# Macaron block (feed-forward, linear attention, feed-forward): identity products ahead of three products of the last steps, and the last gate, sum and store in two halves

## The diff under test

Ahead of the second feed-forward part's R of step 29, K of step 30 and T of step 31, TensorE runs 9, 8 and 5 products of the 128 x 128 identity with itself, into the bank that the product after them overwrites. For that, the wait for the bank to be free comes ahead of the wait for the operand in T, K and R, of all steps and both feed-forward parts. In step 31, V is written in two halves to two banks, each with its own signal; VectorE gates each half, then adds it to x2 (GpSimd's x3_sum of that step is gone), and each half is stored by a DMA of its own.

```diff
--- before.py
+++ after.py
@@ -148,6 +148,7 @@
         psV = bank_V[:, :].rearrange("q (p d) -> q p d", p=2)
         psK = bank_K[:, :].rearrange("q (c n) -> q c n", c=CI)
         psT1, psT2, psTA = by_half(bank_T[:, :]), by_half(bank_T[:, :]), by_half(bank_T[:, :])
+        psVlast = psV[:, 0, :], bank_A0[:, 0:D]
         psQ = bank_R[:, :].rearrange("q (g t) -> q g t", g=G)
         psKV = bank_A0[:, 0:4 * KV].rearrange("q (p n) -> q p n", p=2)
         psKT = bank_A1[:, 0:P]
@@ -172,6 +173,7 @@
             "den", "rden", "o", "oTp", "oT", "wp", "y", "ystats", "ymv", "yveps", "yrstd", "z", "x2")}
         v_out, v_placed = [sem("v_out0"), sem("v_out1")], [sem("v_placed0"), sem("v_placed1")]
         mu_ready = sem("mu_ready")
+        last_vp, last_t1, last_x3 = sem("last_vp"), sem("last_t1"), sem("last_x3")
 
         EARLY = 8
         x_first = [sem(f"x_first{k}") for k in range(EARLY)]
@@ -273,6 +275,11 @@
                 sp_eng.wait_ge(f2.s["y"], upto(k))
                 sp_eng.dma_start(out_dram[k // NT, k % NT], x3[:, q]).then_inc(stored[q], 16)
 
+            def store_last(q):
+                for p in range(2):
+                    sp_eng.wait_ge(last_x3, p + 1)
+                    sp_eng.dma_start(out_dram[LAST // NT, LAST % NT][:, p], x3[:, q, p]).then_inc(stored[q], 16)
+
             def place_v(k, q):
 
                 sp_eng.wait_ge(A["vaug"], upto(k))
@@ -300,7 +307,9 @@
                     load_next(i - LOAD, (i - LOAD) % 2)
                 if 0 <= i - PLACE <= LAST:
                     place_v(i - PLACE, (i - PLACE) % 2)
-                if 0 <= i - STORE <= LAST:
+                if i - STORE == LAST:
+                    store_last(LAST % 2)
+                elif 0 <= i - STORE <= LAST:
                     store(i - STORE, (i - STORE) % 2)
 
             AFTER = STORE + STORE % 2
@@ -314,7 +323,7 @@
             for i in range(STEPS, STEPS + STORE):
                 iteration(i)
             for u in range(2):
-                sp_eng.wait_ge(stored[u], 16 * (STEPS // 2))
+                sp_eng.wait_ge(stored[u], 16 * (STEPS // 2 + (1 if u == LAST % 2 else 0)))
 
 
         @block.tensor
@@ -326,6 +335,11 @@
                 for _ in range(n):
                     mm(out, weights, moving, start=True, stop=True, skip_group_check=True)
 
+
+            def idle_at(k, steps, out, n):
+
+                if isinstance(k, int) and k in steps:
+                    idle_products(out, ident[:], ident[:], n)
 
             pe.wait_ge(consts, 1)
             idle_products(bank_K[:, 0:P], ident[:], ident[:], 8)
@@ -448,14 +462,18 @@
 
 
             def ffn_T(k, q, f, ps, left, d):
+                left(k + d)
+                if f is f2:
+                    idle_at(k, (LAST,), bank_T[:, 0:P], 5)
                 pe.wait_ge(f.s["h"], upto(k))
+                transposes(ps, f.h, f.s["hTp"])
+
+            def ffn_K(k, q, f, left, d):
+
                 left(k + d)
-                transposes(ps, f.h, f.s["hTp"])
-
-            def ffn_K(k, q, f, left, d):
-
+                if f is f2:
+                    idle_at(k, (LAST - 1,), bank_K[:, 0:P], 8)
                 pe.wait_ge(f.s["xk"], upto(k))
-                left(k + d)
                 if f is f1 and isinstance(k, int) and k == 0:
                     pe.wait_ge(w_ready, 1)
                 for co in range(CI):
@@ -465,8 +483,10 @@
 
             def ffn_R(k, q, f, left, d):
 
+                left(k + d)
+                if f is f2:
+                    idle_at(k, (LAST - 2,), bank_R[:, 0:P], 9)
                 pe.wait_ge(f.s["xr"], upto(k))
-                left(k + d)
                 if f is f1 and isinstance(k, int) and k == 0:
                     pe.wait_ge(w_ready, 2)
                 for p in range(2):
@@ -479,9 +499,14 @@
                 left(k + d)
                 if f is f1 and isinstance(k, int) and k == 0:
                     pe.wait_ge(wv_ready, 1)
+                is_last = f is f2 and isinstance(k, int) and k == LAST
                 for p in range(2):
-                    last = products(psV[:, p, :], lambda ci: f.ka[:, q, ci, p, :], lambda ci: wvT[:, ci, :])
-                last.then_inc(f.s["vp"], 1)
+                    last = products(psVlast[p] if is_last else psV[:, p, :],
+                                    lambda ci: f.ka[:, q, ci, p, :], lambda ci: wvT[:, ci, :])
+                    if is_last:
+                        last.then_inc(last_vp, 1)
+                    elif p == 1:
+                        last.then_inc(f.s["vp"], 1)
 
             def attn_T(k, q, left, d):
                 pe.wait_ge(A["h"], upto(k))
@@ -1166,6 +1191,18 @@
                 v.scalar_tensor_tensor(out=f.t1[:], in0=f.th[:], scalar=1.0, in1=psV, op0=ALU.add,
                                        op1=ALU.mult).then_inc(f.s["t1"], 1)
 
+            def last_gate_and_sum(q):
+
+                dve.wait_ge(f2.s["th"], upto(LAST))
+                dve.wait_ge(f2.s["y"], upto(LAST - 1))
+                dve.wait_ge(stored[q], 16 * (LAST // 2))
+                for p in range(2):
+                    dve.wait_ge(last_vp, p + 1)
+                    v.scalar_tensor_tensor(out=f2.t1[:, p], in0=f2.th[:, p], scalar=1.0, in1=psVlast[p], op0=ALU.add,
+                                           op1=ALU.mult).then_inc(last_t1, 1)
+                    dve.wait_ge(last_t1, p + 1)
+                    v.tensor_tensor(x3[:, q, p], x2[:, q, p], f2.t1[:, p], ALU.add).then_inc(last_x3, 1)
+
             def k_bias(k, q):
                 dve.wait_ge(A["kvp"], upto(k))
                 if has(k - 1):
@@ -1462,7 +1499,7 @@
                 mix(31, 1, f2, psT2, "xk", 0, muk, "kp")
                 gate(30, 0, f2)
                 mix(31, 1, f2, psT2, "xr", 1, mur, "rp")
-                gate(31, 1, f2)
+                last_gate_and_sum(1)
 
             run(dve, fill, body, drain)
 
@@ -1680,7 +1717,6 @@
                 y_factors(31, 1)
                 x2_factors(31, 1)
                 x3_sum(30, 0)
-                x3_sum(31, 1)
 
             run(pool, fill, body, drain)
```

## The computation

```python
def ffn(x, W_r, W_k, W_v, mu_r, mu_k):
    x_prev = concatenate([zeros((B, 1, C)), x[:, :-1, :]], axis=1)
    xr = mu_r * x + (1.0 - mu_r) * x_prev
    xk = mu_k * x + (1.0 - mu_k) * x_prev
    r = sigmoid(einsum('btc,dc->btd', xr, W_r))
    k = einsum('btc,dc->btd', xk, W_k)
    return r * einsum('btc,dc->btd', square(relu(k)), W_v)

x = x + 0.5 * ffn(layernorm(x), ...)
x = x + attention(layernorm(x), ...)      # causal linear attention, layer norm of its own
x = x + 0.5 * ffn(layernorm(x), ...)
```

## Where the time went without the edit

| | before |
|---|---|
| time, median of 3 (lowest to highest) | 692.3 us (691.27 to 694.22) |
| the profiled execution's own time | 688.78 us |
| its span | 687.0 us |
| PE busy | 663.3 us (97%) |
| DVE / ACT / POOL busy | 497.1 / 438.0 / 376.9 us |
| PE busy in the stretch 100 to 600 us | 498.46 of 500.00 us |
| granted TensorE clock in each of nine stretches that tile 100 to 683 us | 1.00 |
| store of a step (256 KB), issue to landing | 2.1 us |

### One profiled run, no edit

How to read it: one execution, slowest core, us unless ns; L and a number is a source line. 1 busy time by engine, 2 the same in 40 slices (tenths; PEclk the granted TensorE clock), 3 DMA queues, 4 the chain that set the end, 5 groups by cost and what they waited for, 6 DMA issues and landing times.

```text
span 687.0 us, 28645 instructions
## 1 busy us (share of the span) xinstructions
PE 663.3 (97%) x11095; PEld 578.9 (84%) x11095; DVE 497.1 (72%) x1455; ACT 438.0 (64%) x1121; POOL 376.9 (55%) x705
## 2 busy tenths in 40 slices
PE   8799999999999999999999999999999999999975
PEld 6588788878888888888888888888888888888754
DVE  4657776777777777777777787778777777767772
ACT  4566756657666666667676766767676666655523
POOL 4835445565556566555556555656655555655432
PEclk9999999999999999999999999999999999999999
DMA  6110001101111101111100111110111111001200
GB/s 176 59 17 10 11 10 42 28 21 37 37 38 38 23 20 36 36 38 38 38 13 30 36 36 38 38 34 12 36 36 36 38 38 24 20 20 22 58 16 31
DMA packets 64665, 23.56 MB, mean 34 GB/s; under 512 B 46576, under 2 KB 64624, under 8 KB 64624
## 3 DMA queue, kind: packets, MB, share of 16 engines
q1 hardware_dynamic: 63920, 22.83, 13.6%
q10 hardware_dynamic: 704, 0.16, 0.1%
HBM read 12.36 MB, written 10.62 MB: 33 GB/s over the span
## 4 chain that ended last, share of the span: by engine, by line
PE 93%; DVE 2%; POOL 1%; issue 1%; ACT 1%; DMA 1%; SPq 0%; POOLq 0%; DVEq 0%; ACTq 0%
PE bank_K L376 16%; PE bank_R L376 16%; PE bank_V L376 15%; PE bank_R L512 8%; PE bank_B L376 8%; PE bank_T L445 7%; PE bank_B L551 5%; PE bank_A L545 5%; PE bank_A L376 4%; PE bank_B L580 4%; PE bank_K L529 2%; PE bank_B L445 2%; ACT f_w L835 1%; DMA wr_raw<-in_L_ffn_W_r_dram 1%; PE bank_A L519 1%
## 5 line engine op out<-in xcount | busy, mean ns | idle before, releaser
L835 ACT ACTIVATE f_w<-bank_T,omuk 128x256 f32<-128x256 f32 x128 | 53.7, 471 | 119.5 <-PE bank_T L445 119.5
L376 PE MATMUL bank_K<-f_xk,wkT 128*128 128x256 f32 x512 | 121.8, 381 | 3.9 <-DVE f_xk L1156 3.9
L376 PE MATMUL bank_R<-wrT,f_xr 128*128 128x256 f32 x512 | 121.5, 380 | 2.8 <-DVE f_xr L1156 2.7
L376 PE MATMUL bank_V<-wvT,f_ka 128*128 128x256 f32 x512 | 121.6, 380 | 0.0
L1555 POOL TENSOR_TENSOR x<-x_in,f_t 128x512 f32<-128x512 f32 x32 | 40.8, 1274 | 133.6 <-DVE f_t L1166 133.6
L376 PEld LDWEIGHTS bank_R<-wrT,f_xr 128*128 128x128 f32 x512 | 94.8, 190 | 15.4 <-DVE f_xr L1156 3.3
L376 PEld LDWEIGHTS bank_K<-f_xk,wkT 128*128 128x128 f32 x512 | 92.6, 190 | 17.8 <-DVE f_xk L1156 5.3
L376 PEld LDWEIGHTS bank_V<-wvT,f_ka 128*128 128x128 f32 x512 | 92.7, 190 | 11.0 <-issue 0.7
L1156 DVE SCALAR_TENSOR_TENSOR f_xk<-bank_T,muk,f_w 128x256 f32<-128x256 f32 x128 | 55.9, 478 | 24.8 <-ACT f_w L835 23.4
L1166 DVE SCALAR_TENSOR_TENSOR f_t<-f_th,bank_V 128x512 f32<-128x512 f32 x64 | 43.7, 683 | 32.2 <-ACT f_th L862 13.3
L1561 POOL TENSOR_TENSOR x<-x,f_t 128x512 f32<-128x512 f32 x32 | 40.8, 1276 | 40.7 <-DVE f_t L1166 40.7
(11 more groups left out here) (124 smaller groups left out, 1359.6 us busy)
## 6 DMA issues: line engine op xcount, KB each, us to landing
x_in<-in_L_attn_x_dram SPq DMA_DIRECT2D x32, 256.0 KB, 2.8
out_dram<-x SPq DMA_DIRECT2D x32, 256.0 KB, 2.1
v_scratch<-vaug SPq DMA_DIRECT2D x64, 34.0 KB
vbd<-v_scratch SPq DMA_DIRECT2D x128, 16.0 KB, 2.2
wk_raw<-in_L_ffn_W_k_dram SPq DMA_DIRECT2D x1, 256.0 KB, 3.8
wr_raw<-in_L_ffn_W_r_dram SPq DMA_DIRECT2D x1, 256.0 KB, 4.3
wv_raw<-in_L_ffn_W_v_dram SPq DMA_DIRECT2D x1, 256.0 KB, 4.6
wq_raw<-in_L_attn_Wq_dram SPq DMA_DIRECT2D x1, 256.0 KB, 3.0
```

The lines of the kernel that those rows point to most:

```text
L376: last = mm(out_of, lhs_of(ci), rhs_of(ci), start=ci == 0, stop=ci == CI - 1)
L835: last = activation(f.w[:, i, ci, :, 1:], ps[:, ci], ACT.Identity, scale=omu[:, ci:ci + 1])
```

## Expected

TensorE was taken to bound the loop (busy 498.46 of 500 us), operand waits and a serial tail the last 20 us. About 1.4 us off the tail, with neutral identity products, gave 690.8 us, range 688.9 to 692.8.

## Timing with the edit

Change in run time: -0.6%.

| | before | after |
|---|---|---|
| time, median of 20 (lowest to highest) | 693.75 us (691.27 to 695.49) | 688.96 us (686.55 to 692.37) |
| ratio, 95% interval | | 0.994 (0.9925 to 0.9956) |
| the profiled execution's own time | 688.78 us | 691.84 us |
| its span, mean granted clock | 687.0 us, 0.998 | 690.1 us, 0.995 |

The change makes the kernel faster by 0.6%, about 4.2 us by the ratio (3.1 to 5.2 us). The two profiled executions say the opposite: the one after is the longer by 3 us. Its time lies within the 20 timed ones of its kernel, but the profiled execution of before (688.78 us) is shorter than every one of the 20 timed ones of before. What it lacked, stretches at half clock among TensorE's last products, turns out to be the reason for a large part of the gain.

What follows compares the result with a forecast made beforehand.

Steps and rivals of the forecast that it cites:

- The tail: End of step 31 (V, gate, sum, store): gate and sum 1.1 us earlier, store 0.2 to 0.4 us less, together about 1.4 us.
- the identity products are neutral: Waits before R, K, T of the last steps: no gain, since the clock was granted at 1.00 up to 683 us.
- The clue: Timed median 3.5 us above the profiled execution: if clock is lost in the last waits, a few us could return; no sign seen.
- The gain beyond 0.5%: Whole kernel: the outcome faster by over 0.5%, given a chance of 0.12.
- The price of an identity product: Last waits: from four transposes in 0.66 us, 9, 8 and 5 products need at most about 1.5, 1.3 and 0.8 us.
- The way to slower: T, K, R of all steps: reversed waits exposing 0.04 us for each of 6 x 32 add 7.7 us, giving 698.6 us; not expected.

## Afterwards

### Why the prediction had the direction right and the gain too small

The change makes the kernel 0.6% faster (688.96 against 693.75 us, ratio 0.994, 0.9925 to 0.9956). The ratio stands for 4.2 us (3.1 to 5.2); 1.5 us were forecast (690.8 us against 692.3). Two causes are shown. The shorter tail gives 1.6 us and was forecast. The identity products keep TensorE's clock up through the last steps and were not: two kernels that differ by them alone took 690.54 us with them and 692.47 us without. That 688.96 us lies within the forecast range of 688.9 to 692.8 us, by 0.06 us, is luck. The effect that brought it there had been put at nothing, and the range stood around a time of before from three executions, 692.3 us, where twenty gave 693.75.

**The tail was right.** The prediction had the end as a serial chain (V, gate, sum, store), shortened by 1.1 us of VectorE and GpSimd work and 0.2 to 0.4 us of store, 1.4 us in all. Measured, the span ends 3.1 us after V instead of 4.7 us: 1.6 us. The store of 128 KB lands in 1.7 us where that of 256 KB takes 2.1 us, so half the bytes take off only 0.4 us (stores in the changed kernel: number, size, median us from issue to landing):

```profile
out_dram<-x SPq DMA_DIRECT2D x31, 256.0 KB, 2.1
...
out_dram<-x SPq DMA_DIRECT2D x2, 128.0 KB, 1.7
```

The Trainium skill ("DMA: Bandwidth & Descriptors", section "Anatomy of one DMA — SWDGE (gpsimd) path") puts most of a short transfer's time down to a part that does not grow with the bytes; the two durations here agree, though on a queue of another kind.

**That the identity products are neutral was wrong, and it was the step that failed.** They were said to be able to pay only by the clock, and the clock had been granted at 1.00 in every stretch up to 683 us of the trace. That trace held for one execution, and not for a typical one. Of 29 other executions of the same kernel 17 have a mean granted clock of 0.993 or less, of another 20 it is 13, and its profiled one had 0.998. With V, gate, sum and store in halves alone, and thus the waits as before, a profile shows what such executions can go through: TensorE waits 2.7 us for the operand of R of step 29 and 2.4 us for that of K of step 30, and with each wait comes a stretch of 3.4 us at 1.2 instead of 2.4 GHz. K's eight products take 3.62 us instead of 1.99. The two stretches cost 1.6 and 1.4 us. With the identity products in the waits TensorE stands idle for at most 0.9 us at a time there, and two profiles with all three sets show no half clock among the last products.

The mean clock of an execution does not say where clock was lost, and it counts half clock after the last product too, which costs nothing. So only kernels with the same tail are compared. With the old tail, none of 12 executions with the identity products has a mean clock of 0.993 or less, and 7 of 12 without them, the order of waits being the same. With the new tail it is none of 20 with them and 5 of 12 without them, where the order differs as well. The identity products and the new order of waits together, with the old tail, make the kernel faster by 0.53% (ratio 0.9947, 0.9928 to 0.9966).

The Trainium skill ("TensorE: Matmul & The Clock Gate", section "What's actually happening") has TensorE's clock set to one of two rates by how busy the engine has lately been, as judged at moments that are not tied to the kernel's start. The traces agree: only the rates 1.0 and 0.5 occur. The same wait of R was followed by half clock in one kernel's profile (2.69 us of wait, with the halves alone) and not in others (2.69 us in the kernel before, 2.78 us with identity products ahead of K alone).

**The clue was in the prediction, and was weighed too low.** It noted that the timed executions lay 3.5 us above the profiled one and that lost clock in the waits would then give a few us back, and set this aside as a thing without a sign. The distance was the sign: all 20 timed executions of before, the three known then among them, were slower than the profiled one, by 2.49 us at least, and the 49 timed later by 1.45 us at least. K of step 31 at 1.99 us, which it gave as evidence of an unharmed clock, stands behind a wait of only 0.84 us; R of step 29 and K of step 30, behind the long waits, also took 1.99 us in that one execution. The gain beyond 0.5% that came was given a chance of only 0.12.

**The price of an identity product was too low.** It was taken from the transposes, four in 0.66 us, which gave at most 1.5, 1.3 and 0.8 us for the three sets. They took 2.17, 1.95 and 1.28 us, 0.24 to 0.26 us each. The trace holds two matmul records for each identity product and one for each transpose of the same size. They still fit into waits of 2.7, 2.4 and 1.9 us, and from R of step 29 to K of step 30 it is 13.06 us with and without them.

**The way to slower did not come.** The reversed order of waits was given 7.7 us if it exposed an issue in every step. With the new order of waits alone the kernel took 692.47 us, 0.9986 of before (0.9963 to 1.0009), and its trace keeps its distance to the kernel before within 0.02 us from 188 to 643 us. It had got 1.2 us ahead by 188 us; whether that is the order's doing or scatter stays open.

**What the parts add up to.** One after another, the parts are the new order of waits (1.0 us by its ratio, with an interval from 2.6 us gained to 0.6 us lost), the identity products (1.9 us between the two medians) and the tail (1.6 us in the traces). That makes 4.5 us, inside the interval of 3.1 to 5.2 us. Measured apart, the halves alone gave 2.4 us (0.7 to 4.0) and the rest 3.7 us (2.4 to 5.0), 6.1 us together, more than the whole change; the intervals are wide enough for both to hold. The clock accounts for part of the identity products' 1.9 us. Without them, at the same tail and order, the mean granted clock was 0.9938, with them 0.9960. A stretch of 3.41 us at half clock takes 0.0025 off that mean, so about 0.9 stretches fewer fall into an execution, which at 1.4 to 1.6 us each is some 1.3 us (an estimate from these runs). Whether the rest is more than scatter stays open. Open, too, is each set's share. With only the nine ahead of R the kernel took 689.5 us (ratio 0.9946), with only the eight ahead of K 690.7 us (0.996), without the five ahead of T 689.74 us (0.9942), and the intervals overlap. The profiles show only that an unfilled wait can be followed by half clock although others are filled: K's with R's filled (3.58 us for K's products), T's with R's and K's filled (0.7 us lost up to the last V).

### What to carry to other kernels

Before a clock effect is ruled out from one profile, hold the profiled execution's own time and mean clock against the timed ones: if it is faster than all of them, it shows what the kernel can do and not what it does. Where TensorE's last products wait for a chain of other engines, products that compute nothing, into a bank that the next product overwrites anyway, cost nothing here as long as they ended before the operand came, and filling one wait did not guard the next. Count them by what such a product takes in a trace (0.24 us here), not by transposes of the same size (four in 0.66 us). A serial tail can be shortened by halves, but a store of half the size lands only little sooner (1.7 instead of 2.1 us).

### What the runs showed of the hardware that was not expected

- Half clock came in stretches of 3.41 us, in one case 6.83 us (from 32.64 us on, without the five products ahead of T). They began between 0.4 us before and 1.2 us after the end of a wait of 1.8 to 2.8 us, and not in every execution: the same kernel's spans range from 688.9 to 694.9 us at mean clocks from 0.998 to 0.988 (29 executions of before).
- The clock also falls early. Near 33 us TensorE waits 1.8 us for ScalarE's h in each of the eight profiles. In four of them (the changed kernel, the identity products with the order, nine ahead of R alone, without the five ahead of T) half clock came at the end of this wait or up to 1.2 us later, and cost 1.4 to 1.5 us where it lasted 3.41 us. The changed kernel's profile has another stretch near 157 us, behind 1.8 us of idle TensorE, for 2.0 us. No identity product stands near these places. The two stretches, with 1.0 us lost in the first 10 us, are most of why its profiled execution is 3 us longer than that of before although its tail is shorter. All four profiles with early half clock have the new order of waits, as do two without; whether the order has a part in it is not shown.
- A stretch at half clock in the drain cost 1.4 to 1.6 us where it fell on R of step 29 or K of step 30, and 0.7 us where it fell on V of step 30, behind which K of step 31 otherwise waits 0.8 to 0.9 us for its operand.
